# Cross-attention and feed-forward block: scores ahead of transposes in a slot, tile splits moved between engines and slots, two projection units exchanged, step loop unrolled

## What was changed

In each slot TensorE computes the scores before the transposes; ScalarE does the exponential, and VectorE the maximum, before they copy the transposed chunk. GpSimd normalises the probabilities and makes the lo part of a unit before it splits weights. The tiles of ctx and xn are split by ScalarE (hi) and VectorE (lo) in slots 2, 6 and 10 and no longer by GpSimd in slots 3, 4 and 9 to 12. In the table of units, slots 9 and 11 exchange theirs. The loop over the batches 1 to 6 is unrolled, and the `stand_alone` semaphore increments are gone.

```diff
-         8: ("q", 1, 0), 9: ("o", -1, 0), 11: ("k", 1, 0), 12: ("o", -1, 1), 13: ("k", 1, 1), 15: ("v", 1, 0)}
+         8: ("q", 1, 0), 9: ("k", 1, 0), 11: ("o", -1, 0), 12: ("o", -1, 1), 13: ("k", 1, 1), 15: ("v", 1, 0)}
...
-JOBS = {0: [("us", -1, 0)], 2: [("wq", 1, 0)], 3: [("xn", 1, 0)], 4: [("xn", 1, 1)], 5: [("wk", 1, 0)],
-        8: [("us", -1, 1)], 9: [("ctx", 1, 0)], 10: [("ctx", 1, 1), ("wv", 1, 0)], 11: [("ctx", 1, 2)],
-        12: [("ctx", 1, 3)], 15: [("wo", 0, 0)]}
+JOBS = {0: [("us", -1, 0)], 2: [("wq", 1, 0)], 5: [("wk", 1, 0)], 8: [("us", -1, 1)], 10: [("wv", 1, 0)],
+        15: [("wo", 0, 0)]}
+TILE_SPLITS = {2: [("xn", 0), ("xn", 1)], 6: [("ctx", 0), ("ctx", 1)], 10: [("ctx", 2), ("ctx", 3)]}
...
-    body((-1, QUADS - 1))
-    for q in range(QUADS):
-        body((0, q))
-    with eng.Fori(1, B - 1) as b:
-        for q in range(QUADS):
-            body((b, q))
-    for q in range(QUADS):
-        body((B - 1, q))
-    body((B, 0))
+    for n in range(-1, STEPS + 1):
+        body((n // QUADS, n % QUADS))
...
 # GpSimd, slot s
-                    jobs = [j for j in JOBS.get(s, []) if has_job(at, j[0], j[1])]
-                    for kind, dn, m in jobs:
-                        before_split(at, kind, dn, m)
...
                         pool.tensor_scalar(tile, tile, rinv[:, t:t + 1], 1.0, ALU.mult, ALU.mult).then_inc(normed, 1)
...
+                    jobs = [j for j in JOBS.get(s, []) if has_job(at, j[0], j[1])]
+                    for kind, dn, m in jobs:
+                        before_split(at, kind, dn, m)
...
 # TensorE, slot s
+                    if valid(at, 0):
+                        score(at, s)
                     if turns:
                         transpose_slot(at, dt, gt, jt)
-                    if valid(at, 0):
-                        score(at, s)
...
 # ScalarE, slot s
-                    burst = at_lag(s, PV_LAG)[2] == QT - 1
-                    if not burst and valid(at, dt):
-                        take_chunk(at, dt, gt, jt)
...
-                    if burst and valid(at, dt):
+                    for kind, m in TILE_SPLITS.get(s, []) if takes_tiles(at) else ():
+                        round_tile(at, kind, m)
+                    if valid(at, dt):
                         take_chunk(at, dt, gt, jt)
...
 # VectorE, slot s
-                    burst = at_lag(s, PV_LAG)[2] == QT - 1
-                    if not burst and valid(at, dt):
-                        take_chunk(at, dt, gt, jt)
...
-                    if burst and valid(at, dt):
+                    for kind, m in TILE_SPLITS.get(s, []) if takes_tiles(at) else ():
+                        src, hi, lo = tile_operands(kind, m)
+                        wait_batch(dve, tile_hi[kind], at, TILES_OF[kind], TILES_OF[kind] + m + 1)
+                        dve.tensor_tensor(lo, src, hi.bitcast(F32), ALU.subtract).then_inc(tile_split[kind], 1)
+                    if valid(at, dt):
                         take_chunk(at, dt, gt, jt)
```

More of the change, by code:

```diff
@@ L65 @@
 X_AHEAD = QT + 1
-JOBS = {0: [("us", -1, 0)], 2: [("wq", 1, 0)], 3: [("xn", 1, 0)], 4: [("xn", 1, 1)], 5: [("wk", 1, 0)],
-        8: [("us", -1, 1)], 9: [("ctx", 1, 0)], 10: [("ctx", 1, 1), ("wv", 1, 0)], 11: [("ctx", 1, 2)],
-        12: [("ctx", 1, 3)], 15: [("wo", 0, 0)]}
-PIECES = {"wo": 1, "wk": 1, "ctx": 4, "wq": 1, "xn": 2, "wv": 1, "us": 2}
+JOBS = {0: [("us", -1, 0)], 2: [("wq", 1, 0)], 5: [("wk", 1, 0)], 8: [("us", -1, 1)], 10: [("wv", 1, 0)],
+        15: [("wo", 0, 0)]}
+TILE_SPLITS = {2: [("xn", 0), ("xn", 1)], 6: [("ctx", 0), ("ctx", 1)], 10: [("ctx", 2), ("ctx", 3)]}
+PIECES = {"wo": 1, "wk": 1, "wq": 1, "wv": 1, "us": 2}
+TILES_OF = {"xn": 2, "ctx": 4}
 WEIGHTS = ("wq", "wk", "wv", "wo")
@@ L113, in has_job, with takes_tiles @@
 def has_job(at, kind, dn):
-    return valid(at, dn) and (kind not in ("xn", "ctx") or turn(at, dn) == 0)
+    return valid(at, dn)
+def takes_tiles(at):
+    return at[1] == QUADS - 1 and valid(at, 1)
 def is_first(at):
@@ L351, in attention_stage @@
         split = {k: sem(f"split_{k}") for k in PIECES}
+        tile_hi = {k: sem(f"tile_hi_{k}") for k in TILES_OF}
+        tile_split = {k: sem(f"tile_split_{k}") for k in TILES_OF}
         doubled = {w: sem(f"doubled_{w}") for w in ("wq", "wk", "wv")}
@@ L366, in attention_stage @@
         y_loaded, y_stored = sem("y_loaded"), sem("y_stored")
-        passed_dve, passed_pool, passed_sp = sem("passed_dve"), sem("passed_pool"), sem("passed_sp")
-        passed_pe = sem("passed_pe")
         def unit_to_evacuate(s):
@@ L433, in load_tile_in @@
             def load_tile_in(at, kind, m):
-                if not has_job(at, kind, 1):
+                if not takes_tiles(at):
                     return
@@ L438, in load_tile_in @@
                 before, m0 = TILES_IN[user]
-                count = 2 * (m0 + 1)
-                wait_batch(sp, split[before], at, 2 * PIECES[before],
-                           count + (2 * PIECES[before] if p >= RAW else 0))
+                wait_batch(sp, tile_split[before], at, TILES_OF[before],
+                           m0 + 1 + (TILES_OF[before] if p >= RAW else 0))
                 dst = raw_in[:, p % RAW]
@@ L444, in load_tile_in @@
                     wait_step(sp, tile_stored, at, 16 * 3, 16 * 3)
-                stand_alone(sp, passed_sp)
                 if kind == "ctx":
@@ L521, in body @@
                 store_tile_of_y(at)
+                for kind, m in TILES_IN[2 * RAW:]:
+                    load_tile_in(at, kind, m)
                 store_tile_of_xn(at)
                 double_queries(at, 1, 0)
-                for kind, m in TILES_IN[2 * RAW:]:
-                    load_tile_in(at, kind, m)
                 load_weights(at, "wo", 0)
@@ L540, in operands, with tile_operands, wait_tiles @@
                 return u_raw[:, m], u_hi[:, m], u_lo[:, m]
[L541 to L545, removed]
             hi, lo = {"wq": (wq_hi, wq_lo), "wk": (wk_hi, wk_lo), "wv": (wv_hi, wv_lo), "wo": (wo_hi, wo_lo)}[kind]
             return raw_w[:, WEIGHTS.index(kind) % 2].rearrange("p (c n) -> p c n", c=DC), hi[:, 0:DC], lo[:, 0:DC]
+        def tile_operands(kind, m):
+            src = raw_in[:, TILES_IN.index((kind, m)) % RAW]
+            if kind == "ctx":
+                return src.rearrange("p (c n) -> p c n", c=CHUNKS), ctx_hi[:, m], ctx_lo[:, m]
+            return src.rearrange("p (c n) -> p c n", c=DC), xn_hi[:, DC * m:DC * (m + 1)], xn_lo[:, DC * m:DC * (m + 1)]
         def wait_split(eng, at, kind, dn, count):
[L551 to L554, removed]
+            wait_step(eng, split[kind], at, 2 * PIECES[kind], count + 2 * PIECES[kind] * dn)
+        def wait_tiles(eng, at, kind, dn, count):
+            wait_batch(eng, tile_split[kind], at, TILES_OF[kind], count + TILES_OF[kind] * ((at[1] + dn) // QUADS))
         @block.gpsimd
@@ L574, in before_split @@
                     return
[L575 to L578, removed]
+                wait_step(pool, loaded[kind], at, 16, 16 * (dn + 1))
                 if kind == "wo":
                     wait_step(pool, unit["o"], at, 2, 2 * dn)
-                if kind == "wk" or (kind == "ctx" and m == 0):
+                if kind == "wk":
                     wait_step(pool, unit["k"], at, 4, 4 * dn)
-                if kind == "wq" or (kind == "xn" and m == 0):
+                if kind == "wq":
                     wait_step(pool, unit["q"], at, 2, 2 * dn)
-                if kind == "wv" or (kind == "ctx" and m == 0):
+                if kind == "wv":
                     wait_step(pool, unit["v"], at, 4, 4 * dn)
@@ L605, in body @@
                         wait_step(pool, masked, at, SLOTS, 0)
-                        stand_alone(pool, passed_pool)
                         pool.tensor_scalar(mask_bias[:, 0], mask_raw[:], -MASKED, MASKED, ALU.mult,
@@ L627, in body @@
                             .then_inc(done[kind], 1)
+                    jobs = [j for j in JOBS.get(s, []) if has_job(at, j[0], j[1])]
+                    for kind, dn, m in jobs:
+                        before_split(at, kind, dn, m)
+                        src, hi, lo = operands((kind, dn, m))
+                        if is_first(at):
+                            wait_split(pool, at, kind, dn, 2 * m)
+                        pool.tensor_scalar(hi, src, 1.0, 1.0, ALU.mult, ALU.mult).then_inc(split[kind], 1)
+                        if not is_first(at):
+                            wait_split(pool, at, kind, dn, 2 * m + 1)
+                            pool.tensor_tensor(lo, src, hi.bitcast(F32), ALU.subtract).then_inc(split[kind], 1)
                     if s == X_VAR and valid(at, 1):
@@ L680, in transpose_slot @@
                     wait_step(pe, normed, at, SLOTS, SLOTS * dn + QT * (g + 1))
-                stand_alone(pe, passed_pe)
                 for r in range(2):
@@ L728, in ready @@
                     if m < 2:
-                        wait_split(pe, at, "ctx", dn, 4 * (m + 1))
```

(21 more changed lines are left out.)

## The computation

```python
def reference(x, ctx, mask, Wq, Wkv, Wout, b_out, g1, n1, w1, b1, g2, n2, w2, b2):
    # x (8, 512, 256), ctx (8, 1024, 256), 16 heads of 64, float32
    h = layernorm(x)
    q = heads(h @ Wq.T)
    k, v = heads(split(ctx @ Wkv.T))
    sim = where(mask, q @ k.T * 64 ** -0.5, -max)
    x = x + (softmax(sim) @ v) @ Wout.T + b_out
    h = layernorm(layernorm(x)) * g1 + n1
    h = gelu(h @ ternary(w1).T + b1)
    return x + (layernorm(h) * g2 + n2) @ ternary(w2).T + b2
```

## Baseline

| | |
|---|---|
| median of 3 runs | 2138.21 us (2135.7 to 2142.01) |
| profiled execution: time, span | 2133.48 us, 2131.6 us |
| TensorE, busy in the span | 1930.1 us, 91% |
| GpSimd (POOL), busy | 1567.7 us, 74% |
| VectorE (DVE), busy | 1417.1 us, 66% |
| ScalarE (ACT), busy | 1390.5 us, 65% |
| 150 to 1870 us: TensorE busy | 799.06 + 820.64 us of 1720 us |

### Profiler output for the unedited kernel

The page is one execution under the profiler, slowest core; times in us unless marked ns, Lnnn a source line. Parts: engine busy times, 40 slices in busy tenths (PEclk is TensorE's granted clock), DMA queues, the critical chain, the costliest instruction groups (busy, mean ns, idle before and its releaser), DMA issues. The chain is left out here.

```text
span 2131.6 us, 63759 instructions
## 1 busy us (share of the span) xinstructions
PE 1930.1 (91%) x23772; PEld 1437.8 (67%) x23772; DVE 1417.1 (66%) x2924; ACT 1390.5 (65%) x2447; POOL 1567.7 (74%) x1473
## 2 busy tenths in 40 slices
PE   2799989998999899989999899989998999957998
PEld 1677767776777677766777677767776777635887
DVE  4466666665666566665667566657665666637996
ACT  1577767775777577766777677757776777624665
POOL 2577887787777877787778777787778777526886
PEclk7899999999999999999999999999999999987999
DMA  4443333333333433332333333333333333001110
GB/s 136 97 103 77 84 76 97 77 98 70 101 72 86 99 94 78 91 98 54 92 76 96 81 98 78 83 82 98 79 91 93 78 96 73 16 21 40 43 47 30
DMA packets 170084, 169.46 MB, mean 79 GB/s; under 512 B 88055, under 2 KB 110839, under 8 KB 169501
## 3 DMA queue, kind: packets, MB, share of 16 engines
q1 hardware_dynamic: 169708, 165.01, 30.5%
q0 software_dynamic: 48, 0.13, 0.1%
HBM read 63.33 MB, written 17.83 MB: 38 GB/s over the span
## 5 line engine op out<-in xcount | busy, mean ns | idle before, releaser
L620 POOL TENSOR_SCALAR probs<-probs,rinv 128x1024 f32<-128x1024 f32 x512 | 589.7, 1154 | 368.6 <-DVE rinv L915 361.3
L908 DVE CUSTOM_DVE_ANT_0 s_ps<-s_ps,mask_bias 128x1024 f32<-128x1024 f32 x512 | 630.9, 1232 | 280.1 <-PE s_ps L704 270.4
L847 ACT ACTIVATE probs<-s_ps,low 128x1024 f32<-128x1024 f32 x512 | 568.4, 1110 | 1.6 <-DVE low L908 1.6
L719 PE MATMUL m_ps<-pt,v_sb 128*64 128x512 f32 x2048 | 472.2, 603 | 1.1 <-DVE pt L876 0.9
L687 PEld LDWEIGHTS t_ps<-ident,probs 64*128 64x128 f32 x8192 | 318.3, 140 | 163.4 <-issue 163.4
L876 DVE COPY pt<-t_ps 128x512 f32<-128x512 f32 x512 | 350.5, 685 | 107.1 <-PE t_ps L687 93.1
L687 PE MATMUL t_ps<-ident,probs 64*128 64x64 f32 x8192 | 353.7, 226 | 49.8 <-POOL probs L620 31.6
L818 ACT ACTIVATE pt<-t_ps 128x512 f32<-128x512 f32 x512 | 306.1, 598 | 119.9 <-PE m_ps L719 98.7
L719 PEld LDWEIGHTS m_ps<-pt,v_sb 128*64 128x64 f32 x2048 | 136.9, 138 | 265.5 <-issue 264.0
L703 PE MATMUL s_ps<-k_hi,q_hi 64*128 64x512 f32 x512 | 243.5, 476 | 1.7 <-ACT probs L847 1.7
L704 PE MATMUL s_ps<-k_hi,q_hi 64*128 64x512 f32 x512 | 243.6, 476 | 0.0
(11 more groups left out here) (151 smaller groups left out, 4807.5 us busy)
## 6 DMA issues: line engine op xcount, KB each, us to landing
q_hi<-q_hi SPq DMA_DIRECT2D x128, 128.0 KB, 2.3
q_lo<-q_lo SPq DMA_DIRECT2D x128, 128.0 KB, 2.3
raw_w<-in_wq SPq DMA_DIRECT2D x32, 256.0 KB, 4.1
raw_w<-in_wk SPq DMA_DIRECT2D x32, 256.0 KB, 2.8
wq_hi<-wq_hi SPq DMA_DIRECT2D x64, 128.0 KB, 2.3
wq_lo<-wq_lo SPq DMA_DIRECT2D x64, 128.0 KB, 2.3
raw_in<-in_ctxT SPq DMA_DIRECT2D x32, 256.0 KB, 3.9
raw_w<-in_wv SPq DMA_DIRECT2D x32, 256.0 KB, 3.8
```

The source lines that it names most:

```text
L620: pool.tensor_scalar(tile, tile, rinv[:, t:t + 1], 1.0, ALU.mult, ALU.mult).then_inc(normed, 1)
L719: last = pe.matmul(out, now[:, g, 2 * j + r], chunk, start=j == 0, stop=j == QT - 1)
L847: act.activation(probs[:, t % (2 * QT)], s_ps[:, t % 2], ACT.Exp, bias=low[:, t:t + 1], scale=-1.0, accum_out=rowsum[:, t:t + 1]).then_inc ...
L908: dve.tensor_tensor_reduce(out=tile, in0=tile, in1=bias, scale=1.0, scalar=LARGEST, op0=ALU.add, op1=ALU.min, accum_out=low[:, s:s + 1]).t ...
```

## Measured

New time over old: 1.0659, so slower.

| | before | changed |
|---|---|---|
| time, median of 4 runs each | 2137.48 us | 2279.47 us |
| range | 2135.7 to 2142.01 | 2274.77 to 2282.48 |
| span of the profiled execution | 2131.6 us | 2274.9 us |
| TensorE busy in it | 1930.1 us | 1989.9 us |
| the rest of the span | 201.5 us | 285.0 us |

The ratio is 1.0659 (95% interval 1.0631 to 1.0687): the change makes the kernel slower by 142 us. Of the 143.3 us that the span grew, 83.5 us are idle time of TensorE and 59.8 us are busy time, though TensorE executes the same 23772 matmuls.

The account below looks back on a forecast made before the run. TensorE was taken to set the pace, busy 1619.7 of 1720 us. From 2138 us, 100 us of waits go and 161 us for the wk copies come, giving 2199; some 4 us less at the stage's ends gives 2195 us, range 2160 to 2215.

Parts of the forecast that it names:

- The wait itself: Before the first k unit, now in slot 9: TensorE waits for 16 copies of wk, about 5.2 us per step, 161 us.
- The 3.8 us for the earlier slot: Slot 9: the k unit could begin at 1060.1 us, 3.8 us before the wk copies have landed at 1063.9.
- It is one wait in order: TensorE's wait for the wk copies in each of 31 steps: nothing behind it hides it; 161 us added.
- The waits taken away: TensorE, 150 to 1870 us: waits for u's lo part, ctx tiles, normalised probabilities and loop turns go, 100 us.
- The ends of the attention stage: At the ends of the attention stage some 4 us more of idle time should go.
- The strongest way out named: GpSimd, rid of tile splits, reaches wk early enough; only the gain is left, about 2040 us; faster by over 0.3%: 0.09.

## Afterwards

### Why the prediction was wrong

The direction was right and the time too low: 2195 us were predicted, with a range of 2160 to 2215 us, and 2279.5 us measured. **The main cause of the slowdown is that the first k unit, moved from slot 11 to slot 9, waits 4.9 us in every step for 16 copies of wk, and that TensorE then runs at half its clock.** With the same bytes copied in 8 DMAs and all else of the change kept, the kernel took 2075.9 us; so this one wait and what follows it are worth 204 us. With only the exchange of the two units put into the kernel before, it took 2293.1 us against 2140.7 us, part of it by longer waits for ctx tiles that the changed kernel does not have.

- *The wait itself, forecast as 5.2 us per step, 161 us in all.* Right: 4.9 us were measured in each of 30 steps, and 156.8 us in all 31. Its parts were right too. The 3.8 us for the earlier slot were measured as 3.8 us with the exchange alone; the split of wk came behind a normalisation and a k_lo on GpSimd; SyncE issued the 16 copies in 10.3 us, where 11 were reckoned; and nothing hid the wait.
- *"It is one wait in order", priced at its own length.* This is the step that failed: the busy time was taken to stay as it was. In one step, for instance, TensorE stood still from 1140 to 1144 us, and the granted clock was 0.50 from the end of that wait until about 1150 us; the k unit took 2.69 us in place of 1.50. TensorE's busy time over the whole kernel grew by 59.8 us at an unchanged number of matmuls, where the sum had nothing. That this is the clock and not the new order of the work was shown by adding work. With three needless q units (a projection piece computed again, 4.3 us in all) ahead of the k unit in each step the mean granted clock of the attention stage was 1.00 and the kernel took 2229.0 us, 50.5 us less than without them, and about 59 us of the busy time came back. The trace of before had the evidence: behind a wait of 4.05 us for a ctx tile its granted clock was 0.50 from 276 to 278 us, and it fell so behind all 7 waits for ctx tiles. The Trainium skill, TensorE: Matmul & The Clock Gate, section "HAM oscillation — how this bites in real kernels", describes a kernel that waits for a DMA in every tile and runs at the low clock behind each wait. The trace agrees, with 1.2 GHz behind the wait in each of 30 steps.
- *The waits taken away, forecast as 100 us.* Right in kind, a third too large in net. All four (for the lo part of u, the ctx tiles, the normalised probabilities and the turns of the loop) are gone. In their place stand new small ones that the sum had at nothing, 31 us in all: 19.5 us before the second k unit, 9.4 us for VectorE's copy of the transposed chunk and 1.9 us for the exponential. The first of them is a second price of the exchange, 0.65 us in each step. The two o units now follow each other in slots 11 and 12, VectorE adds the rest of the first (1.26 us) before it reads out the second, and the second k unit needs the place of the second o unit. With the exchange undone these 19.5 us fell to 2.2 us. With the copies of wk in time, the rest of the change made the kernel 65 us faster.
- *The ends of the attention stage, forecast as 4 us less.* Right in size: outside 150 to 1870 us before and 150 to 2010 us after, idle time went from 101.2 to 104.8 us, but the second number holds the first step's wait of 9.1 us for the copies, and without it the ends lost 5.5 us.

Of the 86 us by which the span's growth of 143 us exceeds the forecast of 57 us, 60 us are busy time at the low clock and 26 us idle time. The idle part is the 31 us of new small waits, less 4 us for the wait for the copies and 1.5 us for the ends, which both came out lower than forecast.

- *The strongest way out named, that GpSimd would reach wk in time.* It did not happen: rid of its tile splits GpSimd still ended the split of wk in the same step only at 1132.1 us, 7.2 us before TensorE's last work ahead of the k unit began, and the copies alone take 10.3 us to issue and some 2 us to land.

Undoing the exchange of units within the changed kernel did not bring all of it back: 2165.7 us. There the first o unit waits 2.86 us per step for u, which GpSimd now splits behind a normalisation, and in 21 of 30 steps this wait too is followed by a low clock. Why the clock fell in these steps and not in the other 9, with waits of the same length, stays open.

### What to carry to other kernels

Price a new wait of TensorE at its length plus what the engine loses at the low clock behind it, read from a wait of that length in the trace at hand; here 4.9 us of waiting cost about 6.8 us (60 us of busy time over 31 steps on top). Before a consumer is moved two slots earlier, follow its operand back through every queue: the producer's place on its engine, the issue of each copy, and the landing. Look too at what the unit that moves away gets as its new neighbours: here two o units in a row cost TensorE a wait of 0.65 us in each step. Where a chain of small copies is what is late, join dimensions so that there are fewer of them before changing the order of anything else.

### What the runs showed of the hardware

- The granted clock fell to 0.50 behind all 37 waits of TensorE of 3.5 to 5.7 us that the attention stage has from 150 us on, 7 before and 30 after the change. Behind waits of 2.83 to 3.21 us, with the exchange undone, it fell in 21 of 30 steps; behind the waits of 2.4 to 2.7 us at the loop turns of the kernel before, once in 5; behind 1.5 to 1.8 us, with three added units, once in 7. It did not fall behind the 29 waits of 1.1 us of the kernel before nor behind the 0.65 us waits. So the length of a wait alone did not decide it.
- Needless matmuls made the kernel faster: 2232 more in the span, and 50.5 us less.
- A copy from one half of the partitions to the other costs 0.65 us of SyncE's queue at 32 KB and at 64 KB alike; 16 of them took 10.3 us, 8 took 5.2 us. From issue to landing took 1.9 us at 32 KB and 2.2 us at 64 KB (medians).
